# Attention scores from float32 projections on row groups of the array, in place of bf16 splits stacked through DRAM

## Chip, cores and metric

The kernel runs on all 8 cores of one Trainium2 chip. Each core takes one of four batch entries; the two cores of a pair do everything up to the last attention block alike and then each half of its queries. The metric is the device time of the slowest core in microseconds, from profiled and unprofiled executions of one launch.

## Reference

For a batch entry of T = 750 tokens and D = 192 features (cut to what matters):

```python
h = tok(x)                                  # projection, depthwise conv, gates, layer norm
qkv = layernorm(h) @ w_attn.T + b_attn      # 12 heads of 16 features
att = softmax(causal(q @ k.T / 4))          # per head, 750 x 750
h = h + (att @ v) @ w_proj.T + b_proj
h = h + ffn(layernorm(h))                   # three attention "experts" of 64 features, top-2 gate
```

The change touches only the first attention: the projections q and k, the scores, and the row maxima that the softmax subtracts.

## The kernel before

Tokens lie in NT = 6 tiles of P = 125; a half u is HALF = 375 tokens (three tiles). The 12 heads form NG = 3 groups of HG = 4. One list ORDER, written out as a string of lane letters and merged by `merged`, fixes the order of all steps; each engine's program walks it and issues its own part of every step. TensorE runs in that order; it waits for nothing but semaphores. Results go to a ring of 6 PSUM banks (`banks_in_turn`), two more hold the attention accumulators. WARMERS says how many idle bf16 matmuls of 512 columns TensorE issues ahead of a step (L605).

The steps of the first attention:

- `qk` (n, u): projection of 128 of the 384 rows of q and k for half u, float32, two contractions of 96 rows (L567). Three a half.
- `sp`, `pw`, `ld`: each projected value is split into three bf16 parts (ScalarE L861, L867, VectorE L1088, GpSimd L1334). SP's queue writes them to DRAM (L528, L533) and reads them back (L544) as stacks of 6 x 16 = 96 rows for each head, so that one bf16 matmul over 96 rows gives the score to nearly float32. The writes and reads are waited for.
- `s1` (g, u, i, h): scores with queries in the partitions, for query tile i against keys up to it (L670), plus a bf16 mask on the diagonal block over 125 rows (L672). One, two or four heads a step. VectorE takes the row maximum over the keys (L1104, L1106).
- `ms`, `mt`, `md`: the maxima of a group and half, split in two, are transposed (L677), copied by ScalarE, and put as two more rows under the query stacks through DRAM; the key stacks have rows of -1 there.
- `s2` (g, u, i, h): the same scores with keys in the partitions and less the maximum (L688, bf16 over 98 rows). ScalarE takes the exponential (L881), GpSimd clears the diagonal's upper part (`cm`, L1344).
- `pv`: product with the values (L707). Four heads go on four groups of 32 columns of the array, float32, 375, 250 or 125 streamed columns. `ya`, `yt` copy and turn the accumulator.

Other steps between them: `xe`, `cv`, `xz`, `g`, `y` (the token block), layer norms, `v`, `p` (projections by token, L576), and after them the ffn (`n2`, `fk`, `vg`, `sf`, `px`, `pf`, `p2`). A float32 matmul stands as two records in the profile.

Of the kernel before, what the change touches and what calls it, by code (L numbers as in the profile page):

```python
# [29 lines left out]
P, NT = 125, 6  # L30
# [18 lines left out]
QPARTS = (0, 0, 0, 1, 1, 2)  # L49
STACK = DH * len(QPARTS)  # L50
RUNS = ((0, 3), (3, 2), (5, 1))
WL = 128
HTP = HALF + WL - P
# [4 lines left out]
BLOCKS = ((0, 0, 0, 0, 2 * HG), (1, 0, 1, 0, 2 * HG), (2, 0, 1, 2 * HG, HG), (2, DH * HG, 0, 2 * HG, HG))  # L58
SENT = (BLOCKS[:2], BLOCKS[2:])


def stationary(t, h, i):

    c = P * (i % TT)
    return t[:, i // TT, h, c:c + WL]


def s1_heads(i):

    return (4, 4, 2, 2, 1, 1)[i]  # L70


def s2_heads(u, i):

    return 2 if i <= TT * u else 4
# [6 lines left out]
def writes(block):  # L82

    return 2 if block[2] else len(RUNS)


def maxima(u, g):
    return [("s1", g, u, i, h) for i in range(TT * u, TT * u + TT) for h in range(0, HG, s1_heads(i))
            ] + [("ms", g, u), ("mt", g, u), ("md", g, u)]
# [22 lines left out]
def lanes():  # L112
# [34 lines left out]
def merged(turns):  # L147
# [17 lines left out]
    a2&c#bcaBaCba%c2b2cbB$A2Cd2A3fB2feC2eCBg5Eg2DFgl2kjFlkjDG2EiG4hGqG(qiJ2q2jKoKo2po2pIqLoIpLpnk!qpOpO2rOrO  # L165
    PrO!rOsOm!2sO!3O2Js2!4OPt!P!2t!P2t!2tKP2!2PR!4PR!RPM!PQ2!RQo!PRQRQRQ!QRQ!2HRQR!SQS!2Q!3QS!pSqS2uSu!S!2S2
    !2T!T!4T2uL!T!T2OT!Tv!T!u!8z!UxU2VzxyUXNXyY2-+-2Z+Z+,w,W-/:,-.-/*w:.P</);<);=2.:W>2);)?Q)=)?<@)2@>_?[]{_
    ^@{|}|
# [3 lines left out]
BANKS_OF = {"xe": 1, "xz": 2, "y": 2, "nt": 2, "qk": 1, "v": 2, "mt": 1, "yt": 1, "ot": 2, "p": 2, "n2": 2,  # L172
# [3 lines left out]
def banks_of(key):  # L176
    what = key[0]
    if what == "s1":
        return 1 if key[3] == 0 or (key[3] == TT and s1_heads(TT) == 1) else 2
    if what == "s2":  # L180
        return 1 if key[3] == TT * key[2] + TT - 1 else 2
# [41 lines left out]
CONV_BY_POOL = (2,)  # L223
OUTER = (0, 2, 3)


def kind(key):

    what = key[0]
    if what == "cv" and key[1] in CONV_BY_POOL or what == "ws" and key[1] or what in ("sp", "hs") and key[2]:  # L230
        return what + "_pool"
    if what == "px" and key[2] in COPIED_BY_ACT:
        return what + "_act"
    return what
# [5 lines left out]
for _k in ORDER:  # L240
# [5 lines left out]
WARMERS = {('xe', 0, 0): 15, ('xz', 0, 0): 22, ('y', 0): 13, ('qk', 2, 0): 4, ('s1', 2, 0, 0, 0): 35,  # L246
# [6 lines left out]
SPLIT = [k for k in ORDER if k[0] == "qk"]  # L253
# [41 lines left out]
def audio_tower(nc, xt, w96, w128, cols, rows, out):  # L295
    with ExitStack() as ctx:
# [30 lines left out]
        parts = sb("parts", [128, 2, QKT, 3, HTP], BF16)  # L327
        rest = sb("rest", [128, 2, HALF])
        qs = sb("qs", [STACK + 2, 2, H, HTP], BF16)
        ks = sb("ks", [STACK + 2, 2, H, HTP], BF16)  # L330
        minus = sb("minus", [2, HTP], BF16)
        vaug = sb("vaug", [P, NT, H, VS])
        m3 = sb("m3", [P, NG, 2, 2, HG * TT])
        mhi = sb("mhi", [P, NG, 2, HG * TT], BF16)
        mrow = sb("mrow", [2 * HG * TT, NG, 2, P], BF16)
# [55 lines left out]
        def own_turned(e, j):  # L391
# [3 lines left out]

        stackd = {b: nc.dram_tensor(f"stack{b[0]}{b[2]}d", [2, 3 if b[2] else len(QPARTS), DH * b[4], HTP], BF16,
                                    kind="Internal").ap() for b in BLOCKS}
        rowsd = nc.dram_tensor("rowsd", [NG, 2, 2 * HG * TT, P], BF16, kind="Internal").ap()

# [4 lines left out]
        filled = {k: sem(f"filled_{k}") for k in KINDS if k in BANKS_OF or k in ("s1", "s2", "sf", "px", "px_act", "pf", "p2", "pv")}  # L404
        half_done = {k: sem(f"half_done_{k}") for k in KINDS
                     if k in ("cv", "cv_pool", "hs", "hs_pool", "ws_pool", "xz", "qk", "sp", "sp_pool", "qo", "pf")}
# [10 lines left out]
        stack_w = {b: [sem(f"stack_w{b[0]}{b[2]}{n}") for n in range(writes(b))] for b in BLOCKS}  # L417
        stack_r = [[sem(f"stack_r{n}{u}") for u in HALVES] for n in range(len(SENT))]
        rows_w = [[sem(f"rows_w{g}{u}") for u in HALVES] for g in range(NG)]
        rows_r = [[sem(f"rows_r{g}{u}") for u in HALVES] for g in range(NG)]  # L420
        minus_in = sem("minus_in")
# [73 lines left out]
        def _(sp):  # L495
# [9 lines left out]
            for o in (0, HD):  # L505
                for p, e, k, p0, n in WP_ROWS:
                    sp.dma_start(Wp[o + p:o + p + n, e, :], w96[p0:p0 + n, k, O_WP:W96]).then_inc(wp_in, 16)
            for key in ORDER:
                what = key[0]
                if what == "kz":  # L510

                    sp.wait_ge(*done("kz"))
                    sp.dma_start(ks[STACK:STACK + 2].rearrange("p u h c -> p (u h) c"),
                                 minus[:, :].unsqueeze(1).to_broadcast([2, 2 * H, HTP])).then_inc(minus_in, 16)
                elif what == "pw":

                    _, n, u = key
                    sp.wait_ge(*done("kz"))
                    for part, written in enumerate((halfway("qk", n, u), halfway("sp", n, u), done("sp", n, u))):
                        sp.wait_ge(*written)  # L520
                        for block in BLOCKS:
                            tile, p0, side, _, heads = block
                            if tile != n or (side and not part):
                                continue
                            own = parts[p0:p0 + DH * heads, u, tile]
                            if side:
                                a, z_ = ((0, 2), (2, 3))[part - 1]
                                sp.dma_start(stackd[block][u, a:z_].rearrange("r p t -> p r t"), own[:, a:z_]  # L528
                                             ).then_inc(stack_w[block][part - 1], 16)
                            else:  # L530
                                r0, count = RUNS[part]
                                src = own[:, part:part + 1].to_broadcast([DH * heads, count, HTP])
                                sp.dma_start(stackd[block][u, r0:r0 + count].rearrange("r p t -> p r t"), src  # L533
                                             ).then_inc(stack_w[block][part], 16)
                elif what == "ld":

                    _, n, u = key
                    for block in sorted(SENT[n], key=lambda b: b[2]):
                        _, _, side, h0, heads = block
                        for n_read, (r0, count) in enumerate(RUNS[::-1] if side else ((0, len(QPARTS)),)):  # L540
                            if n_read == 0 or count == 3:
                                for landed in stack_w[block][:1] if side and n_read == 0 else stack_w[block]:
                                    sp.wait_ge(landed, 16 * (u + 1))
                            sp.dma_start((qs, ks)[side][DH * r0:DH * (r0 + count), u, h0:h0 + heads].rearrange("p h t -> p (h t)"),  # L544
                                         stackd[block][u, 0:count].rearrange("r (i h) t -> (r i) (h t)", h=heads)
                                         ).then_inc(stack_r[n][u], 16)
                elif what == "md":

                    _, g, u = key
                    sp.wait_ge(*done("mt", g, u))  # L550
                    sp.dma_start(rowsd[g, u], mrow[:, g, u, :]).then_inc(rows_w[g][u], 16)
                    sp.wait_ge(rows_w[g][u], 16)
                    sp.dma_start(qs[STACK:STACK + 2, u, HG * g:HG * (g + 1), 0:HALF],
# [895 lines left out]
```

## Time and profile before

| | |
|---|---|
| Time, median of 3 runs | 195.64 us (193.54, 195.64, 197.44) |
| The profiled execution's own time | 192.85 us |
| Span on its slowest core | 191.1 us (cores: 186.8 to 191.1) |
| Granted TensorE clock | 0.994 to 1.000 on all cores |
| TensorE busy | 176.4 us, 1174 matmul records |
| VectorE, ScalarE, GpSimd busy | 116.7, 95.6, 61.3 us |
| HBM read, written | 7.87 MB, 2.94 MB |

The span is the time from the first to the last instruction of a core; the rest of the device time lies around it. Starts in the trace are counted from the start of the span.

### The profile page before, as it was taken

Reading aid. Unit: us, or ns where it says so; the run is one execution under the profiler, and the core shown is the slowest. Engines: PE = TensorE matmul, PEld = TensorE weight load, DVE = VectorE, ACT = ScalarE, POOL = GpSimd, SP = SyncE. Lnnn points to the kernel's source line nnn. Section 1 sums busy time; section 2 is a strip of 40 time slices with the busy share of each in tenths; the row PEclk is TensorE's granted clock in tenths of the full one; section 3 lists DMA queues with packets and bytes.
Section 4 is the critical chain, followed back from the end, with each engine's and each line's share of the span. In section 5 each row is a group of like instructions: output and inputs, shape, how many; then the busy total and the mean of one; then the engine's idle time right before and its main releaser. Section 6 shows DMA issues by size and latency. Waiting matters only on the chain.

```text
span 191.1 us, 3356 instructions; the slowest of 8 cores (186.8 to 191.1 us)
## 1 busy us (share of the span) xinstructions
PE 176.4 (92%) x1174; PEld 113.0 (59%) x1174; DVE 116.7 (61%) x252; ACT 95.6 (50%) x177; POOL 61.3 (32%) x90
## 2 busy tenths in 40 slices
PE   7999999899999797997899999999999989999990
PEld 2455697799594364752445557443435836757890
DVE  4159985088369746950787879765011452999852
ACT  3056674222451023040267653679895586989730
POOL 5009486611501933050033300061603055093000
PEclk9999999999999999999999999999999999999998
DMA  4999310000069989564021310000000000000001
GB/s 107 197 269 202 116 32 0 0 2 3 0 147 94 175 194 158 59 153 91 6 67 32 85 40 3 3 0 5 1 3 0 2 0 2 0 3 0 3 0 60
DMA packets 8958, 11.06 MB, mean 58 GB/s; under 512 B 1242, under 2 KB 7665, under 8 KB 8942
## 3 DMA queue, kind: packets, MB, share of 16 engines
q1 hardware_dynamic: 8460, 10.44, 27.0%
q10 hardware_dynamic: 482, 0.41, 1.0%
q8 instruction: 10, 0.16, 0.4%
q14 instruction: 6, 0.05, 0.1%
HBM read 7.87 MB, written 2.94 MB: 57 GB/s over the span
## 4 chain that ended last, share of the span: by engine, by line
PE 57%; DMA 13%; DVE 12%; ACT 9%; issue 4%; SPq 2%; POOL 1%; DVEq 0%; ACTq 0%
PE ps L636 10%; PE ps L707 8%; PE ps L567 8%; PE ps L688 7%; PE ps L670 5%; PE ps L605 4%; DMA ks<-stack11d 4%; DMA stack11d<-parts 4%; PE ps L576 4%; DMA ks<-stack21d 3%; PE ps L598 3%; DMA stack20d<-parts 3%; ACT pt L881 2%; PE ps L770 2%; DVE m L1106 2%
## 5 line engine op out<-in xcount | busy, mean ns | idle before, releaser
L881 ACT ACTIVATE pt<-ps 125x750 f32<-125x750 f32 (+2 forms) x42 | 31.7, 796 | 15.7 <-PE ps L688 15.4
L605 PE MATMUL ps<-warm 128*128 128x512 bf16 x130 | 30.2, 379 | 0.0
L670 PE MATMUL ps<-ks,qs 96*128 96x375 bf16 (+2 forms) x108 | 21.4, 288 | 4.3 <-DMA ks<-stack11d 2.6
L1344 POOL TENSOR_SCALAR_AFFINE_SELECT pt<-pt 125x500 f32<-125x500 f32 x18 | 11.2, 634 | 40.1 <-ACT pt L881 40.1
L1104 DVE TENSOR_REDUCE m<-ps 125x1 f32<-125x625 f32 (+1 forms) x24 | 20.3, 870 | 5.5 <-PE ps L672 5.4
L1106 DVE TENSOR_REDUCE m<-ps 125x2 f32<-125x750 f32 (+3 forms) x18 | 17.8, 1020 | 8.8 <-PE ps L672 8.8
L605 PEld LDWEIGHTS ps<-warm 128*128 128x128 bf16 x130 | 12.5, 98 | 13.8 <-issue 0.4
L688 PE MATMUL ps<-qs,ks 98*128 98x375 bf16 (+2 forms) x108 | 19.3, 289 | 1.0 <-DVE m L1104 0.4
L636 PE MATMUL ps<-hs,ws 128*128 128x376 f32 x108 | 19.0, 335 | 0.1
L636 PEld LDWEIGHTS ps<-hs,ws 128*128 128x128 f32 x108 | 18.5, 188 | 0.6 <-issue 0.6
L707 PE MATMUL ps<-pt,vaug 125*32 125x375 f32 (+2 forms) x216 | 17.8, 418 | 0.1
L567 PE MATMUL ps<-nT,W 96*128 96x375 f32 x48 | 16.6, 484 | 1.0 <-ACT nT L855 1.0
L670 PEld LDWEIGHTS ps<-ks,qs 96*128 96x128 bf16 x108 | 8.9, 98 | 12.1 <-issue 6.1
L688 PEld LDWEIGHTS ps<-qs,ks 98*128 98x128 bf16 x108 | 8.0, 98 | 10.5 <-ACT pt L881 4.6
L672 PE MATMUL ps<-mask_q,idb 125*128 125x125 bf16 x72 | 14.2, 219 | 0.0
L567 PEld LDWEIGHTS ps<-nT,W 96*128 96x128 f32 x48 | 8.6, 189 | 6.5 <-issue 1.1
L1291 POOL TENSOR_TENSOR cv<-cv,scaled 128x375 f32<-128x375 f32 (+2 forms) x6 | 6.6, 1098 | 11.6 <-ACT scaled L819 11.3
L1121 DVE RECIPROCAL rl<-ps 125x12 f32<-125x12 f32 x6 | 1.4, 230 | 13.6 <-PE ps L715 13.6
L1325 POOL TENSOR_TENSOR rs<-va,expo 125x3 f32<-125x3 f32 x4 | 3.4, 856 | 19.4 <-DVE va L995 19.4
L845 ACT ACTIVATE tg<-ps 128x750 f32<-128x750 f32 x6 | 4.8, 802 | 8.9 <-PE ps L636 8.9
L1028 DVE SCALAR_TENSOR_TENSOR cv<-ps,Cc,cv 128x375 f32<-128x375 f32 (+2 forms) x12 | 7.2, 606 | 3.1 <-ACT cv L811 2.8
L576 PE MATMUL ps<-W,nT 96*125 96x192 f32 (+1 forms) x48 | 9.0, 340 | 0.0
(162 smaller groups left out, 305.0 us busy)
## 6 DMA issues: line engine op xcount, KB each, us to landing
W<-w_dram SPq DMA_DIRECT2D x3, 384.0 KB, 8.9
qs<-stack00d SPq DMA_DIRECT2D x2, 567.0 KB, 5.7
R<-rows_dram SPq DMA_DIRECT2D x1, 626.5 KB
W<-w_dram SPq DMA_DIRECT2D x1, 600.0 KB, 17.2
stack00d<-parts SPq DMA_DIRECT2D x2, 283.5 KB, 7.0
qs<-stack20d SPq DMA_DIRECT2D x2, 283.5 KB, 3.7
ks<-stack11d SPq DMA_DIRECT2D x2, 283.5 KB, 6.9
W<-w_dram SPq DMA_DIRECT2D x1, 432.0 KB, 11.6
```

The source lines that it names most:

```text
L567: mm = nc.tensor.matmul(d[0:m, 0:z_ - a], W[:, k, o:o + m], src[:, k, a:z_], start=(k == 0), stop=(k == NK - 1))
L576: mm = nc.tensor.matmul(d[0:P, step * t:step * t + width], src[:, k, P * (first + t):P * (first + t + 1)], w[k], start=(k == 0), stop=(k = ...
L605: nc.tensor.matmul(acc[:, 0:BANK], warm[:, 0:128], warm[:, :], start=True, stop=True)
L636: mm = nc.tensor.matmul(d[:, BANK * s:BANK * s + FCUT], gated(wsum[a], n)[:, k, 128 * s:128 * (s + 1)], hsum[b][:, k, u], start=(k == a == ...
L670: nc.tensor.matmul(d[0:WL, c + HALF * v:c + HALF * v + n], q, ks[0:STACK, v, HG * g + h + k, 0:n], start=True, stop=(v < u))
L672: mm = nc.tensor.matmul(d[0:WL, c + P * i:c + P * (i + 1)], idb[0:P, 0:WL], mask_q[:, :], start=False, stop=True)
L688: mm = nc.tensor.matmul(d[0:WL, c:c + HALF - a], stationary(ks, HG * g + h + k, i), qs[:, u, HG * g + h + k, a:HALF], start=True, stop=True)
L707: mm = nc.tensor.matmul(acc[VS * h:VS * (h + 1), o + c:o + HALF], vaug[:, i, HG * g + h, :], heads_pt[:, slot, h, c:HALF], start=(i == 0), ...
L881: ins = nc.scalar.activation(heads_pt[:, n % PSLOTS, h:h + heads, a:HALF], ring(key)[0:P, :].rearrange("p (h c) -> p h c", h=heads)[:, :, ...
L1104: ins = nc.vector.tensor_reduce(dst, ring(key)[0:P, C1:C1 + z0], AX.X, ALU.max)
L1106: ins = nc.vector.tensor_reduce(dst, ring(key)[0:P, :].rearrange("p (h c) -> p h c", h=heads)[:, :, 0:z0], AX.X, ALU.max)
L1344: ins = nc.gpsimd.affine_select(out=diag, in_=diag, compare_op=ALU.is_ge, fill=0.0, base=0, pattern=[[0, HG], [1, P]], channel_multiplier=-1)
```

## The change

Nothing is split and nothing passes through DRAM. The 384 projected rows are laid out in six tiles (group g, q or k) in which head a of the group has partitions 32a to 32a+15; partition 32a+16 is 0 under q and -1 under k, through the bias, and the others do not contribute. So a head's score is a float32 matmul over 32 rows in one of four row groups, and heads of one step run on different row groups and write different banks. The weights for it (`Wq`) are spread by GpSimd (`kz`); four small transfers lay out the bias. The maxima of a group go to columns 32a+16 of `mz`; three transposes (`mt`) and one VectorE add put them into `qT`. The scores of the second half's queries against the first half's keys become steps of their own (`s0`), with a maximum of their own. All of `s0`, `s1`, `s2` is done two heads at a time, or four where 125 columns suffice. ORDER, WARMERS and the banks follow. Also `xz` begins with its second tile, after another order of the conv steps.

```diff
-QPARTS = (0, 0, 0, 1, 1, 2)
-STACK = DH * len(QPARTS)
+QT = 2 * NG
-    return (4, 4, 2, 2, 1, 1)[i]
+    return (4, 2, 2)[d]
 def s2_heads(u, i):
-    return 2 if i <= TT * u else 4
+    return 4 if i == TT * u + TT - 1 else 2
-        m += [[("qk", n, u), ("sp", n, u), ("pw", n, u)] for n in range(QKT)] + [[("ld", n, u)] for n in range(len(SENT))]
+        m += [[("qk", 2 * g, u), ("qk", 2 * g + 1, u)] for g in range(NG)]
-WARMERS = {('xe', 0, 0): 15, ('xz', 0, 0): 22, ('y', 0): 13, ('qk', 2, 0): 4, ('s1', 2, 0, 0, 0): 35,
-           ('nt', 1): 2, ('s1', 0, 0, 2, 2): 5, ('s1', 1, 0, 1, 0): 1, ('mt', 2, 0): 1, ('s1', 0, 1, 3, 0): 22,
-           ('s1', 0, 1, 4, 0): 2, ('s2', 0, 0, 0, 0): 2, ('yt', 1, 1): 1, ('yt', 2, 1): 2, ('ot', 1): 3,
-           ('n2', 1): 3, ('fk', 0, 1): 3, ('sf', 1, 1): 2, ('sf', 2, 1): 6, ('s1', 0, 0, 0, 0): 6}
+WARMERS = {('xe', 0, 0): 15, ('xz', 1, 0): 13, ('y', 0): 13, ('qk', 0, 0): 4, ('s1', 0, 0, 0, 0): 3,
+           ('s1', 0, 0, 1, 2): 1, ('ot', 1): 3, ('n2', 1): 3, ('fk', 0, 1): 4, ('sf', 1, 0): 4}
...
+                    for k in range(NK):
+                        mm = nc.tensor.matmul(d[:, 0:HALF], Wq[:, k, HG * n:HG * (n + 1), :].rearrange("p h c -> p (h c)"),
+                                              nT[:, k, half(u)], start=(k == 0), stop=(k == NK - 1))
...
+                elif what == "s0":
+                    for k in range(2):
+                        r = slice(VS * (h + k), VS * (h + k + 1))
+                        mm = nc.tensor.matmul(d[0:P, BANK * k:BANK * k + HALF], qT[r, g, P * i:P * (i + 1)], kT[r, g, 0:HALF],
+                                              start=True, stop=True)
...
+                    n = P * (i % TT + 1)
+                    for k in range(s1_heads(i % TT)):
+                        r = slice(VS * (h + k), VS * (h + k + 1))
+                        nc.tensor.matmul(d[0:P, BANK * k:BANK * k + n], qT[r, g, P * i:P * (i + 1)],
+                                         kT[r, g, HALF * u:HALF * u + n], start=True, stop=False)
+                    for k in range(s1_heads(i % TT)):
+                        mm = nc.tensor.matmul(d[0:P, BANK * k + n - P:BANK * k + n], idb[0:P, 0:P], mask_q[:, :],
                                               start=False, stop=True)
...
+                    for t in range(TT):
+                        mm = nc.tensor.transpose(d[:, P * t:P * (t + 1)], mz[:, g, u, t, :], idf[0:P, 0:P])
...
+                    for k in range(s2_heads(u, i)):
+                        r = slice(VS * (h + k), VS * (h + k + 1))
+                        mm = nc.tensor.matmul(d[0:P, BANK * k:BANK * k + HALF - a], kT[r, g, P * i:P * (i + 1)],
+                                              qT[r, g, HALF * u + a:HALF * (u + 1)], start=True, stop=True)
...
+                    ins = nc.vector.tensor_tensor(qT[:, g, half(u)], ring(key)[:, 0:HALF], qT[:, g, half(u)], ALU.add)
...
+                    ins = nc.gpsimd.tensor_copy(Wq[:, :, :, 0:DH], W[:, :, O_QK:O_QK + 2 * D].rearrange("p k (x i) -> p k x i", i=DH))
```

The new order, decoded, from the first projection on (step and its indices): qk00 qk10 s10000 s10010 b00 s10012 g11 s10020 s10022 y1 g01 mt00 v0 m01 g21 qk20 fz s20000 s20002 r01 n01 qk30 s20010 s20012 qk40 m11 s11000 cm000 vb0 qk50 s20020 ..., and in the second half, for example: s20120 s0250 pv010 s20122 s0252 ms1 s20130 pv011 s20132 s12130 pv012.

## Rows read from the trace of the kernel before

**Rows 1.** The page: the span and the busy time of each engine.
```profile
span 191.1 us, 3356 instructions; the slowest of 8 cores (186.8 to 191.1 us)
PE 176.4 (92%) x1174; PEld 113.0 (59%) x1174; DVE 116.7 (61%) x252; ACT 95.6 (50%) x177; POOL 61.3 (32%) x90
```

**Rows 2.** Stretches: length, busy PE, PEld, DVE, ACT, POOL (instructions), clock, DMA.
```profile
91.00:144.00 53.00, 50.70 (x454) 25.91 (x455) 33.68 (x58) 35.26 (x52) 13.56 (x20) 1.00 0.09 22
...
49.00:146.50 97.50, 91.01 (x700) 50.96 (x700) 59.31 (x112) 46.64 (x76) 28.88 (x40) 1.00 0.36 65
```

**Rows 3.** Chain that ended last (start, length, what), 54 to 91 us.
```profile
54.34 5.17 DMA stack20d<-parts
...
60.93 5.52 DMA ks<-stack21d
...
74.92 7.28 DMA stack11d<-parts
...
83.09 7.83 DMA ks<-stack11d
```

**Rows 4.** Stretch 49 to 91 us, the warmers of L605 alone.
```profile
49.00:91.00 42.00, 16.69 (x72) 6.96 (x72) 1.00 0.72 122
```

**Rows 5.** Chain, 97 to 101 us: values (L707) and bf16 score pairs.
```profile
97.19 0.77 PE ps L707 x8
...
98.66 0.32 PE ps L688 x2
...
99.55 0.56 PE ps L707 x8
100.11 0.43 PE ps L688 x2
...
100.91 0.35 PE ps L707 x8
```

**Rows 6.** Chain ahead of and behind the attention.
```profile
17.29 4.75 PE ps L605 x22
...
22.14 9.47 PE ps L636 x54
...
49.06 1.51 PE ps L567 x4
...
146.01 0.49 ACT ysb L892
...
148.76 1.26 PE ps L567 x4
```

**Rows 7.** Groups by form: line, engine, tiles, shape, count, busy us, mean ns, idle.
```profile
L567 PE MATMUL ps<-nT,W 96*128 96x375 f32 x48 | 16.6, 484 | 1.0 <-ACT nT L855 1.0
L670 PE MATMUL ps<-ks,qs 96*128 96x375 bf16 x60 | 16.3, 324 | 2.2 <-DMA ks<-stack11d 1.6 <-issue 0.3 <-ACT pt L881 0.2
L672 PE MATMUL ps<-mask_q,idb 125*128 125x125 bf16 x72 | 14.2, 219 | 0.0
L707 PE MATMUL ps<-pt,vaug 125*32 125x375 f32 x120 | 12.4, 489 | 0.0
```

**Rows 8.** The page's costliest groups: exponentials and maxima.
```profile
L881 ACT ACTIVATE pt<-ps 125x750 f32<-125x750 f32 (+2 forms) x42 | 31.7, 796 | 15.7 <-PE ps L688 15.4
...
L1106 DVE TENSOR_REDUCE m<-ps 125x2 f32<-125x750 f32 (+3 forms) x18 | 17.8, 1020 | 8.8 <-PE ps L672 8.8
```

**Rows 9.** Chain at 175 to 180 us, and one stretch as in rows 2.
```profile
175.53 1.33 PE ps L759 x10
...
177.89 1.44 PE ps L770 x24
...
97.19:97.96 0.77, 0.77 (x10) 0.16 (x11) 0.77 (x2) 0.72 (x1) 0.00 (x0) 1.00 0.00 0
```

**Rows 10.** Timeline of GpSimd: start, length, what, idle before it.
```profile
14.56 3.72 POOL L1291 TENSOR_TENSOR cv<-cv,scaled 128x374 f32<-128x374 f32 x3 [10.68 <-ACT scaled L819]
18.24 2.21 POOL L1298 TENSOR_TENSOR ws<-W,ws 128x768 fp32r<-128x768 f32 x1
```

More of the change, by code:

```diff
@@ L178, in banks_of @@
     if what == "s1":
-        return 1 if key[3] == 0 or (key[3] == TT and s1_heads(TT) == 1) else 2
+        return s1_heads(key[3] % TT)
     if what == "s2":
-        return 1 if key[3] == TT * key[2] + TT - 1 else 2
+        return s2_heads(key[2], key[3])
     if what == "p":
@@ L223 @@
 CONV_BY_POOL = (2,)
+COPIED_BY_DVE = ((1, 0), (3, 0), (5, 0))
 OUTER = (0, 2, 3)
@@ L416, in audio_tower @@
         wp_in = sem("wp_in")
[L417 to L421, printed above, removed]
+        blank = sem("blank")
+        bq_in = sem("bq_in")
         stored = sem("stored")
@@ L507, in _ @@
                     sp.dma_start(Wp[o + p:o + p + n, e, :], w96[p0:p0 + n, k, O_WP:W96]).then_inc(wp_in, 16)
+            sp.wait_ge(blank, 2)
+            for a in range(HG):
+                src = cols[:, C_QK:C_FQK].rearrange("(b a i) c -> a i b c", b=2, a=HG)[a]
+                sp.dma_start(bq[VS * a:VS * a + DH], src).then_inc(bq_in, 16)
             for key in ORDER:
                 what = key[0]
[L510 to L553, printed above, removed]
-                                 rowsd[g, u].rearrange("(a h t) c -> a h (t c)", a=2, h=HG)).then_inc(rows_r[g][u], 16)
-                elif what == "st":
@@ L557, in _ @@
+                if what == "st":
                     for j in (0, 2):
@@ L855, in _ @@
                     ins = nc.scalar.activation(dst[:, :, half(u)], pair(ring(key), KH), ACT.Copy)
-                elif what == "qk":
+                elif what == "qk" and key[1:] not in COPIED_BY_DVE:
                     _, n, u = key
-                    act.wait_ge(c_in, 16)
+                    act.wait_ge(bq_in, 16 * HG)
                     act.wait_ge(*full(*key))
-                    nc.scalar.activation(parts[:, u, n, 0, 0:HALF], ring(key)[:, 0:HALF], ACT.Identity,
-                                         bias=Cc[:, C_QK + n:C_QK + n + 1]).then_inc(half_done[kind(key)], 1)
-                elif what == "sp":
-                    _, n, u = key
-                    act.wait_ge(*done("qk", n, u))
-                    nc.scalar.activation(parts[:, u, n, 1, 0:HALF], rest[:, SPLIT.index(("qk", n, u)) % 2, :], ACT.Copy
-                                         ).then_inc(half_done[kind(key)], 1)
+                    ins = nc.scalar.activation((qT, kT)[n % 2][:, n // 2, half(u)], ring(key)[:, 0:HALF], ACT.Identity,
+                                               bias=bq[:, n % 2, n // 2:n // 2 + 1])
                 elif what == "s2":
@@ L1006, in _ @@
             nc.vector.memset(warm[:, :], 0.0).then_inc(warmed, 1)
+            for side in range(2):
+                nc.vector.memset(bq[:, side, :], -float(side)).then_inc(blank, 1)
             nc.vector.memset(vaug[:, :, :, :], 0.0).then_inc(ones, 1)
@@ L1081, in _ @@
                     normalise("n1", 1, hn, h0, key[1])
-                elif what == "qk":
+                elif what == "qk" and key[1:] in COPIED_BY_DVE:
                     _, n, u = key
-                    dve.wait_ge(*halfway(*key))
-                    m = SPLIT.index(key)
-                    if m >= 2:
-                        dve.wait_ge(*done("sp", *SPLIT[m - 2][1:]))
-                    ins = nc.vector.scalar_tensor_tensor(
-                        rest[:, m % 2, :], ring(key)[:, 0:HALF], Cc[:, C_QK + n:C_QK + n + 1], parts[:, u, n, 0, 0:HALF],
-                        ALU.add, ALU.subtract)
-                elif what == "sp" and not key[2]:
-                    _, n, u = key
-                    dve.wait_ge(*halfway(*key))
-                    ins = nc.vector.tensor_tensor(parts[:, u, n, 2, 0:HALF], rest[:, SPLIT.index(("qk", n, u)) % 2, :], parts[:, u, n, 1, 0:HALF],
-                                                  ALU.subtract)
+                    dve.wait_ge(bq_in, 16 * HG)
+                    dve.wait_ge(*full(*key))
+                    ins = nc.vector.tensor_scalar((qT, kT)[n % 2][:, n // 2, half(u)], ring(key)[:, 0:HALF], bq[:, n % 2, n // 2:n // 2 + 1], 1.0,
+                                                  ALU.add, ALU.mult)
+                elif what == "s0":
+                    _, g, i, h = key
+                    dve.wait_ge(*full(*key))
+                    ins = nc.vector.tensor_reduce(m2[:, g, 0, i - TT, h:h + 2],
+                                                  ring(key)[0:P, :].rearrange("p (h c) -> p h c", h=2)[:, :, 0:HALF], AX.X, ALU.max)
                 elif what == "s1":
@@ L1281, in _ @@
             pool.wait_ge(made, N_MADE)
+            nc.gpsimd.memset(mz[:, :, :, :, :], 0.0)
+            then(nc.gpsimd.memset(Wq[:, :, :, :], 0.0))
             for key in ORDER:
```

127 lines of the change are left out of this document (47 added, 80 removed).

## The prediction

> **What bounds the kernel now.** I read the page first for the shares: TensorE is busy 92% of the span, VectorE 61%, ScalarE 50% [rows 1]. That alone would say "TensorE bound", so the next view is the table by stage, and then the chain of waits in order of time. The chain shows two kinds of time after the first projection starts at 49.06 us. Up to about 91 us it runs twice through DRAM: the split parts go out (5.17 and 7.28 us) and the stacks come back (5.52 and 7.83 us) [rows 3]. TensorE looks busy there only because 72 warmers, busy 16.7 us, fill it [rows 4]. From 91 to 144 us the chain is TensorE nearly all the time, and TensorE is busy 50.7 of 53.0 us, at a granted clock of 1.00 (2.4 GHz), while VectorE has 33.7 and ScalarE 35.3 us [rows 2, 5]. So there is slack to win ahead of 91 us and none behind it: whatever is added to TensorE there moves the end.
>
> To add work up I use streamed columns at 2.4 GHz, checked against rows: a bf16 pair of 375 columns takes 0.32 us (2 x 375 / 2.4 = 0.31), four records of a float32 projection of 375 columns take 1.26 us [rows 5, 6]. A float32 matmul is two records, each at two cycles per column: 0.315 us a record, 0.63 us a matmul, four times the bf16 one. With the shapes of [rows 7] and the counts of the code the stretch 49.0 to 146.5 us, 97.5 us long (it ends with the copy of the last attention accumulator [rows 6]), holds: scores 63,000 columns / 2.4 = 26.3 us; warmers 16.9; all else (projections 7.5, 54 token records 8.6, masks 3.8, transposes 2.0, products with values 13.1) 35.0. Sum 78.2 us.
>
> The rest is switches and waits. The products with values use four column groups at once: eight records of 375 columns take 0.77 us where one after the other they would take 2.5, so four tiles do run together; two passes are 0.63, so going into the tiled mode costs 0.14 us. The same comes out of 250 columns (0.56 - 0.42) and 125 (0.35 - 0.21). A bf16 pair right behind such a group takes 0.43 instead of 0.32: 0.11 us to come out [rows 5]. I take 0.12 us a switch; following the order, 42 switches are 5.0 us. That leaves 14.3 us of waits and gaps in the stretch, some 7.5 of them behind 91 us.
>
> The Trainium skill ("TensorEngine Tiling (Array Packing)", Key Properties) says that changing the tiling mode drains TensorE. The 0.14 and 0.11 us above agree. By that rule every change between score, mask and values pays, which speaks against this change; a kernel where only the values paid would save the 10 us worked out below.
>
> **The change, part by part.** Removed: the three-way split (12 ScalarE instructions, 9 of VectorE, 3 of GpSimd), 20 write and 16 read transfers of stacks, 12 of the maxima's rows, the two DRAM waits [rows 3], and nearly all warmers of this stretch (four stay inside it, 0.9 us). VectorE and ScalarE change little: the maxima read the same number of elements in 48 instructions instead of 42, the exponentials likewise 48 for 42, at about 0.8 to 1.0 us for 750 elements [rows 8]; three more adds, nine ScalarE and three VectorE copies of projections take the place of the split. Neither engine comes near 97 us (59 and 47 busy in the stretch [rows 2]); they are not the bound.
>
> Projections: six tiles of 128 rows a half, not three, so 24 more records x 0.315 = +7.5 us. Transposes of the maxima: 18 for 6, each one pass of 125 columns, +0.6. All else is 35.0 + 7.5 + 0.6 + 0.9 of warmers = 44.0 us.
>
> Scores: the same 63,000 columns, now float32 at K = 32, thus 105 us if nothing overlaps. The steps are pairs of heads on two row groups: 60 pairs of 375 columns (18 s0, 12 s1, 30 s2), 24 of 250, 12 quads of 125. No row shows row groups; the nearest are the column groups: four tiles of 375 columns in 0.77 us [rows 5], and, closest to a pair, two tiles of 64 columns: 24 records of 125 columns in 1.44 us, where 24 x 0.104 = 2.5 us would be serial [rows 9]. So pairs run together: 60 x 0.625 + 24 x 0.417 + 12 x 0.208 = 50.0 us. Bounds: 26 us when all four heads of a tile always run together, 105 us when none do.
>
> Two neighbouring steps with different heads can overlap too, if the second finds its two banks free. Along the new order 24 such neighbours stand with no switch between; a full overlap of all saves 14 us, three ring slots of two banks with a 0.8 us evacuation each [rows 8] allow about 8. I take -8.
>
> Switches: each of the 30 s1 steps puts a bf16 mask on the whole array between row-tiled steps, and every projection, transpose and values step switches as well. Along the new order there are 126 switches against 42: 126 x 0.12 = 15.1 us. Bounds 0.10 to 0.14 each: 12.6 to 17.6.
>
> Weight loads: ten transposes, each with a float32 load of 125 columns, take 1.33 us although a pass is 0.05, so loads are paced at about 0.133 us [rows 9]. A pair has four loads, 0.53 us, under its 0.63. If loads for different row groups cannot overlap, the quads (eight loads, 1.06 against 0.21) lose 10 us, the 250 pairs 2.7, and the overlap above goes: up to +20. The column groups put eight loads in 0.16 us together (the TensorE load row of the 0.77 us window [rows 9]), so I take 0 and keep 20 as the bound. The Trainium skill ("TensorE: Matmul & The Clock Gate", LDWEIGHTS) says a load's time goes with its columns, not its rows: 125 / 1.2 = 104 ns, an estimate. By that, quarter-height heads load no faster; no row here shows such a load.
>
> Waits and gaps: 7.5 us behind 91 us today, mostly on evacuations. TensorE will be slower against its readers, and there is no DRAM wait; I take 6, bounds 3 and 15.
>
> Sum: 44.0 + 50.0 - 8 + 15.1 + 6 = 107 us for the stretch, against 97.5: **+9.6 us**.
>
> Ahead of it: the first gated product starts at 22.14 us, when 22 warmers end and the conv results are ready; now 13 warmers, another conv order and the second weight tile first. The warmers would end at 17.29 + 13 x 0.216 = 20.1, but GpSimd's weight part (2.2 us, behind its conv adds that end at 18.3) holds it to 20.5 to 21.5 [rows 6, 10]: -1 us. GpSimd's new memsets lie in its 10.7 us idle time before the conv, its copy of the projection weights (up to 2 us, from the 768-column row) before the gate products, which have slack except for the last; were that cover gone it would cost 2 us. The four small bias transfers on SP queue behind the weights, 25 us before their first reader; SP has nothing else to do before the store. Behind 146.5 us the steps and counts are as before: 0.
>
> Profiled execution: 192.85 + 9.6 - 1 = 201.5 us. The runs shown have a median of 195.64, 2.8 above it; so the predicted time is **204 us**, 4% slower.
>
> **Rivals.**
> 1. Full overlap. Row groups work as independent queues, all 24 neighbours overlap, and gaps shrink to 5: 44.0 + 50.0 - 14 + 15.1 + 5 = 100, so +2.6 - 1: about 197 us, no change that can be told. For it: the code issues a values step head by head, two passes each, and still all four heads run together, so a tile's second pass does not hold up the next tile. Against: banks. The Trainium skill ("TensorE: Matmul & The Clock Gate", Part 3) gives 3.07 times for four row tiles; the trace's 2.5 / 0.77 is 3.2.
> 2. Faster. A head group costs like a values step, because overlap also works across masks and other full-array work, with no drain for row tiles: scores 26 us, switches 42 x 0.12 = 5, gaps 8: 83 us, so -14 - 1: about 181 us; with half of it 188. The single mechanism is that row tiles do not drain; it decides once it saves over 13 us of my 107. Against: 0.11 to 0.14 us at every column switch.
> 3. Loads serialize, or pairs hardly overlap: +20, 222 us or more.
> 4. VectorE's order stalls the first half: reductions stand behind the second half's layer norm; perhaps 3 us, inside the range.
>
> **How the numbers follow.** Forecast case 0.50, rival 1 0.22, rival 2 0.17, rival 3 0.11. The likeliest gives 204; its own range, from the bounds of switches, gaps and overlap, is 197 to 215. To hold 8 in 10 the range goes down to half of rival 2 and up toward rival 3: **188 to 217**. A difference under about 2% can't be told from no change. Faster by over 2% (under 191.7): 0.17. Slower by over 2% (over 199.6): the forecast's most, 0.47, and rival 3: 0.58. Within 2%: 0.25.
>
> **What would show it.** No DRAM step in the chain; s1 starts about 3 us after the first projection. Score pairs of 375 columns start 0.63 to 0.65 us apart, a score step before a mask about 0.35 us more. TensorE busy over 90% from 49 us on, with few warmers; the last accumulator copy at about 155 us instead of 146.5; then 41 us of tail as now. Wrong: pairs at 1.25 us (no concurrency), loads of neighbouring heads 0.13 us apart, four heads in 0.65 us throughout, or an end of attention before 146 us.

## The result and the profile after

The changed kernel takes 208.45 us (208.37 to 208.8), the kernel before on the same chips 194.59 us (a fourth execution, 193.16 us, joins the three known before): a ratio of 1.074, 95% interval 1.065 to 1.084. It is 7% slower; the profiled execution took 208.8 us.

The page of the changed kernel, span and engines, which answer to [rows 1], and what was moved:

```profile
span 207.1 us, 3647 instructions; the slowest of 8 cores (205.8 to 207.1 us)
...
PE 196.6 (95%) x1334; PEld 120.2 (58%) x1339; DVE 116.1 (56%) x251; ACT 94.3 (46%) x174; POOL 62.3 (30%) x88
...
PEclk9999999999999999999999999999999999999998
...
HBM read 4.35 MB, written 0.29 MB: 22 GB/s over the span
```

The traffic through DRAM is gone (2.65 MB less written), no DMA stands in the chain, and TensorE got 20 us more work. The attention stretch, from the first projection to where the last accumulator is turned, as in [rows 2]; the two lines are the same stretch whole and its second part:

```profile
49.10:163.20 114.10, 113.01 (x878) 58.95 (x878) 57.69 (x109) 44.80 (x73) 25.22 (x36) 1.00 0.01 1
...
92.00:163.20 71.20, 70.38 (x605) 34.66 (x605) 31.75 (x57) 34.35 (x55) 13.40 (x20) 1.00 0.01 1
```

114.1 us stand against 97.5 before, with VectorE and ScalarE no busier. That is the whole loss: ahead of the stretch (49.1 us in both) and behind it (43.9 us for 44.6) nothing was lost. The chain shows what it is made of (start, length, what):

```profile
83.70 0.95 PE ps L590 x3
84.65 0.84 PE ps L604 x8
85.49 1.46 PE ps L590 x4
86.94 0.32 PE ps L629 x3
...
123.10 0.83 PE ps L615 x4
123.92 0.26 PE ps L618 x2
124.18 0.83 PE ps L615 x4
125.01 0.26 PE ps L618 x2
125.27 2.00 PE ps L513 x12
127.27 0.83 PE ps L637 x4
128.10 0.63 PE ps L604 x4
128.73 0.77 PE ps L656 x8
```

L590 is the projection, L604, L615, L637 the scores of `s0`, `s1`, `s2`, L618 the mask, L629 the transposes of the maxima, L513 projections by token, L656 the values. Read three things. A pair of 375 columns (x4) right behind another row-tiled step takes 0.63 us, which is two passes of 0.3125: two heads do run together. The same pair behind a mask or a full-array step takes 0.83: 0.20 us for the change, half of it a gap ahead of the step and half a later second pass. And four heads as two neighbouring pairs (L604 x8) take 0.84 us, hardly more than one pair, so neighbours on other row groups overlap in full. The projection L590 takes 1.46 us behind a row-tiled step; before, behind full-array work, it was 1.26 [rows 6]: 0.20 again.

I laid out all TensorE records of both stretches by their starts, with columns / 2.4 GHz as length (twice that for a float32 pass, but not for a transpose), and took what is left uncovered by what stands on either side:

| us | before | after |
|---|---|---|
| covered by stream | 79.1 | 88.4 |
| of it warmers | 16.9 | 0.9 |
| changes of tiling mode (number) | 4.9 (42) | 14.0 (127) |
| gaps inside row-tiled work | none | 5.2 (62) |
| gaps inside full-array and column-tiled work | 13.2 | 6.4 |
| sum | 97.2 | 114.0 |

Real stream grew by 25.3 us, changes by 9.1, row-tiled gaps by 5.2; warmers gave back 16.0 and the full-array gaps 6.8. Of the real stream the scores are 43.3 us now and were 26.2, the values 14.2 and 14.1. Each kind of change costs about the same: from row-tiled scores to a mask 0.09 us, from a mask to row-tiled scores 0.10, into and out of the values 0.09 to 0.10 (behind a transpose it is 0.15). Of the 62 gaps inside row-tiled work 50 are longer than 0.08 us, the median is 0.097; nearly all (55) lie between the first and the second pass of the first step behind a change.

### The profile page after: what moved, and what is told of

The parts are those of the page before. It is cut to its first block, busy times and chain, and to the rows that moved or that the text cites. A ratio compares the mean times of both kernels' runs of the same rounds, so it can differ in the third digit from the quotient of the medians.

```text
span 207.1 us, 3647 instructions; the slowest of 8 cores (205.8 to 207.1 us)
## 1 busy us (share of the span) xinstructions
PE 196.6 (95%) x1334; PEld 120.2 (58%) x1339; DVE 116.1 (56%) x251; ACT 94.3 (46%) x174; POOL 62.3 (30%) x88
## 4 chain that ended last, share of the span: by engine, by line
PE 84%; ACT 5%; DVE 4%; POOL 3%; issue 2%; DVEq 0%; ACTq 0%; POOLq 0%
PE ps L637 13%; PE ps L513 9%; PE ps L615 8%; PE ps L573 8%; PE ps L590 8%; PE ps L656 7%; PE ps L604 5%; PE ps L504 4%; PE ps L618 4%; PE ps L535 3%; PE ps L708 2%; PE ps L719 2%; PE ps L542 2%; POOL cv L1231 2%; DVE hs L985 1%
## 5 line engine op out<-in xcount | busy, mean ns | idle before, releaser
L824 ACT ACTIVATE pt<-ps 125x750 f32<-125x750 f32 (+1 forms) x48 | 33.2, 717 | 30.5 <-PE ps L637 30.5
L637 PE MATMUL ps<-qT,kT 32*125 32x375 f32 (+2 forms) x216 | 30.6, 453 | 0.5 <-ACT pt L824 0.4
L615 PE MATMUL ps<-kT,qT 32*125 32x125 f32 (+2 forms) x144 | 22.4, 415 | 0.2 <-DVE kT L1027 0.2
L1032 DVE TENSOR_REDUCE m<-ps 125x2 f32<-125x750 f32 x18 | 16.5, 936 | 9.4 <-PE ps L604 9.4
L637 PEld LDWEIGHTS ps<-qT,kT 32*125 32x125 f32 x216 | 12.3, 180 | 13.6 <-ACT pt L824 5.5
L573 PEld LDWEIGHTS ps<-hs,ws 128*128 128x128 f32 x108 | 18.4, 188 | 2.3 <-issue 1.8
L656 PE MATMUL ps<-pt,vaug 125*32 125x375 f32 (+2 forms) x216 | 18.6, 420 | 0.2 <-POOL pt L1279 0.2
L1040 DVE TENSOR_REDUCE m<-ps 125x2 f32<-125x500 f32 (+2 forms) x15 | 11.7, 781 | 11.9 <-PE ps L618 11.8
L590 PE MATMUL ps<-nT,Wq 96*128 96x375 f32 x48 | 17.7, 495 | 0.1
L1040 DVE TENSOR_REDUCE mz<-ps 125x2 f32<-125x500 f32 (+2 forms) x15 | 11.8, 784 | 7.1 <-PE ps L618 6.5
L604 PE MATMUL ps<-kT,qT 32*125 32x375 f32 x72 | 13.4, 507 | 0.2 <-ACT pt L824 0.2
L615 PEld LDWEIGHTS ps<-kT,qT 32*125 32x125 f32 x144 | 9.6, 180 | 6.1 <-ACT pt L824 2.0
L618 PEld LDWEIGHTS ps<-mask_q,idb 125*125 125x125 bf16 x72 | 6.4, 136 | 11.2 <-issue 10.5
L590 PEld LDWEIGHTS ps<-nT,Wq 96*128 96x128 f32 x48 | 8.3, 189 | 6.3 <-issue 2.5
L542 PE MATMUL ps<-warm 128*128 128x512 bf16 x46 | 11.1, 384 | 0.2
L618 PE MATMUL ps<-mask_q,idb 125*125 125x125 bf16 x72 | 10.5, 242 | 0.0
L656 PEld LDWEIGHTS ps<-pt,vaug 125*32 125x32 f32 x216 | 4.4, 108 | 9.4 <-issue 6.7
L1231 POOL TENSOR_TENSOR cv<-cv,scaled 128x375 f32<-128x375 f32 (+2 forms) x6 | 6.4, 1067 | 10.4 <-ACT scaled L768 10.1
```

Of the source, the lines that this page charges most:

```text
L542: nc.tensor.matmul(acc[:, 0:BANK], warm[:, 0:128], warm[:, :], start=True, stop=True)
L573: mm = nc.tensor.matmul(d[:, BANK * s:BANK * s + FCUT], gated(wsum[a], n)[:, k, 128 * s:128 * (s + 1)], hsum[b][:, k, u], start=(k == a == ...
L590: mm = nc.tensor.matmul(d[:, 0:HALF], Wq[:, k, HG * n:HG * (n + 1), :].rearrange("p h c -> p (h c)"), nT[:, k, half(u)], start=(k == 0), s ...
L604: mm = nc.tensor.matmul(d[0:P, BANK * k:BANK * k + HALF], qT[r, g, P * i:P * (i + 1)], kT[r, g, 0:HALF], start=True, stop=True)
L615: nc.tensor.matmul(d[0:P, BANK * k:BANK * k + n], qT[r, g, P * i:P * (i + 1)], kT[r, g, HALF * u:HALF * u + n], start=True, stop=False)
L618: mm = nc.tensor.matmul(d[0:P, BANK * k + n - P:BANK * k + n], idb[0:P, 0:P], mask_q[:, :], start=False, stop=True)
```

## Experiments

Times of the kernel before differ from chip to chip (195.32 us where e1 to e4 ran, 197.99 for e5 to e8, 194.52 for e9 to e12); each ratio is against its runs on the same chip. Where a run fell to half TensorE clock, its cores are told apart. A core's span is about 1.7 us shorter than the device time.

**e1, no masks.** The 72 mask matmuls of `s1` are left out; the maxima then include later keys of the diagonal block.

```diff
-                        nc.tensor.matmul(d[0:P, BANK * k:BANK * k + n], qT[r, g, P * i:P * (i + 1)],
-                                         kT[r, g, HALF * u:HALF * u + n], start=True, stop=False)
-                    for k in range(s1_heads(i % TT)):
-                        mm = nc.tensor.matmul(d[0:P, BANK * k + n - P:BANK * k + n], idb[0:P, 0:P], mask_q[:, :],
-                                              start=False, stop=True)
+                        mm = nc.tensor.matmul(d[0:P, BANK * k:BANK * k + n], qT[r, g, P * i:P * (i + 1)],
+                                         kT[r, g, HALF * u:HALF * u + n], start=True, stop=True)
```

> The changed kernel without the 72 mask matmuls of the s1 steps. What the maxima are taken over then includes later keys of the diagonal block; the softmax only needs any shift at or above the true maximum, so the output stays the same function. Theory (the profile after: a change of tiling mode costs 0.11 us and an exposed float32 weight load of 125 columns another 0.10 us): masks 3.75 us of stream, 38 of 127 switches, 16 of 60 row-tiled runs whose first load is exposed, and some more overlap go: 3.75 + 4.2 + 1.6 + 2.5 = 12 us less, about 196.5 us. Rival (switches and loads cost nothing beside other work, only columns count): 3.75 us less, about 204.5 us.

Measured 197.84 us, 10.6 less than the changed kernel, where the masks' columns are 3.75 us. So two thirds of what the masks cost was not their columns. Laid out like the two kernels above, the stretch of e1 is 10.9 us shorter: 3.75 us of mask columns, 2.0 of score stream, as more neighbours overlap, 2.9 at changes (90 for 127), 0.9 in row-tiled gaps and 1.4 in gaps of full-array and column-tiled work. It stays above the kernel before, though by less than 2%: ratio 1.014 (1.009 to 1.019). In its chain the readers come in, which may be where the rest of the expected 12 us went:

```profile
104.39 0.60 ACT pt L821
...
105.97 0.95 DVE m L1029
```

**e8, no masks in the kernel before**, the same edit at its `s1`.

> The kernel before without its 72 mask matmuls, the output the same function as in e1. There a mask stands between full-array matmuls, so no switch and no exposed load goes with it. Theory: only the columns of the half that lies in the TensorE-bound stretch count, 36 x 0.052 = 1.9 us, plus up to as much in shorter waits: 191 to 193 us. Rival (a mask costs its whole latency of 0.2 us): 186 us or less.

Measured 197.67 us against 197.99 for the kernel before on that chip: nothing that can be told, where 2 to 4 us less were expected. In the profiled execution six of its cores also lost the full clock for 3 to 10 us, in or just behind the waits on DRAM. On the two that kept it the stretch to the last accumulator copy was 93.5 and 93.8 us, where the cores of the kernel before had 93.4 to 97.0. So this run gives no price of a mask. The trace of the kernel before has one: a mask between full-array matmuls holds the chain for 0.06 us, hardly more than its 0.052 us of columns.

```profile
96.04 0.22 PE ps L670 x2
96.26 0.06 PE ps L672
```

In the changed kernel a mask cost nearly three times its columns.

**e2, two row groups only.** Heads 2 and 3 are computed from the rows of heads 0 and 1, in all three kinds of score steps.

```diff
-                        r = slice(VS * (h + k), VS * (h + k + 1))
+                        r = slice(VS * ((h + k) % 2), VS * ((h + k) % 2 + 1))
```

> The changed kernel with heads 2 and 3 of a group computed from the rows of heads 0 and 1, on row groups 0 and 1 (the output is not the reference's); every matmul, wait and bank stays. It takes away only the overlap of neighbouring pairs on different row groups and the four-head parallelism of the 125-column quads. Theory: the trace after has 94.1 us of stream at two heads at a time and covers it in 88.4 us, so 5.7 us of overlap; lost, plus the quads (12 x 0.21 = 2.5 us), gives 216 to 217 us. Rival (neighbours hardly overlap, quads are paced by loads): under 210 us.

Measured 219.15 us, 10.7 more (8 expected). The step that took 0.84 us for four heads shows where:

```profile
86.32 1.46 PE ps L604 x8
87.78 1.46 PE ps L590 x4
```

1.46 - 0.84 = 0.62 us is one pair. Laid out as above, the score stream of e2 is 53.7 us for 43.3, which is 10.4 of the 10.7 us. The quads are 2.5 of it, so overlap of neighbours is worth 7.9 us, not the 5.7 that this expectation took: 94.1 us left out that heads of one step start 0.007 us apart, and values and scores each stream a little over 1 us longer by that. One of the four executions took 290.08 us, with four cores at a granted clock of 0.69 to 0.73 and the other four at 216 to 217 us as in the rest.

**e3, one row group**, `r = slice(0, VS)`.

> The changed kernel with every head computed from the rows of head 0 on row group 0 (the output is not the reference's). Theory (pairs really stream side by side at 0.63 us for two heads of 375 columns): the scores need 105 us of stream instead of 44.3, so 60 us more, about 268 us. Rival (loads or the write port already serialize the heads, concurrency is worth little): under 235 us.

Measured 415.53 us. Were two heads no faster together than one after the other, this could be at most the changed kernel with its whole stretch at half clock, 208.8 + 114 = 323 us; so the heads did run together. But the number is not the price of it: TensorE fell to half clock at 56 us, came back for 7 to 20 us, and stayed at half for most of the next 300 us. The clock line of its page, and one stretch inside as in [rows 2] (the clock is the number behind GpSimd's):

```profile
PEclk9999977555555555555555555555555555569999
```

```profile
200.00:300.00 100.00, 100.00 (x273) 53.95 (x272) 16.66 (x32) 14.52 (x21) 4.02 (x6) 0.50 0.00 0
```

TensorE was busy 100.0 of 100 us here and still at 0.50. It had records in flight all the time, the scores on a quarter of its rows. Whether that is the reason is not shown.

**e4, bf16 for the maxima.** GpSimd copies each projected tile to bf16; `s0` and `s1` read the copies, `s2` stays float32.

```diff
+                elif what == "qk":
+                    _, n, u = key
+                    pool.wait_ge(*done(*key))
+                    nc.gpsimd.tensor_copy((qB, kB)[n % 2][:, n // 2, half(u)], (qT, kT)[n % 2][:, n // 2, half(u)]).then_inc(low, 1)
...
-                        mm = nc.tensor.matmul(d[0:P, BANK * k:BANK * k + HALF], qT[r, g, P * i:P * (i + 1)], kT[r, g, 0:HALF],
+                        mm = nc.tensor.matmul(d[0:P, BANK * k:BANK * k + HALF], qB[r, g, P * i:P * (i + 1)], kB[r, g, 0:HALF],
...
```

> The changed kernel with the scores that serve only the maxima (s0 and s1) in bf16: GpSimd copies each projection tile to bf16 and TensorE reads those; s2 stays float32, so the output is the same function. Theory (float32 columns at four times the bf16 time are what the stretch is made of): s0 and s1 stream 6.3 us instead of 25.0; less overlap is lost with it (about 3 us) and 48 loads are shorter (2 us): 17 to 18 us less, about 191 us. Rival (TensorE waits for the evacuations by VectorE and ScalarE anyway, so columns are not the bound): about 202 us or more.

Measured 228.47 us (222.48 in the profiled execution): less stream, 20 us slower. The cores say why (span, mean granted clock):

```profile
core 0: 199.1 us, clock 0.983
...
core 4: 199.2 us, clock 0.983
core 5: 220.5 us, clock 0.863
core 6: 220.8 us, clock 0.863
```

All fell to half clock for 3.4 us at 56 to 58 us and again at 72 to 75 us; cores 0 and 4 came back after 3.4 us, cores 5 and 6 after 54.6 us. The two that came back took 199 us, of which 3.4 are lost to 6.8 us at half clock. That leaves a span of 196 us, 10 to 11 us under the changed kernel's, where 17 to 18 were expected. Neither theory had the clock in it.

**e6, e4 and e1 together.**

> Both e1 and e4 together in the changed kernel: bf16 scores for the maxima and no mask matmuls, the output the same function. Theory (the two costs are separate and add): 208.5 - 12 - 17.5 = 179 us, with 2 to 3 us given back because VectorE's maxima, 0.8 to 0.9 us a step, begin to hold up TensorE: 180 to 183 us, faster than both kernels. Rival (the evacuations become the bound): about 190 us.

Measured 228.97 us, clock 0.81 to 0.88; all cores were at half clock for 51 to 89 us. The sum of two savings came out no faster than either, and says nothing of whether they add.

**e5, bf16 for all scores**: `qT` and `kT` are bf16 tiles, nothing else.

```diff
-        qT = sb("qT", [128, NG, T])
-        kT = sb("kT", [128, NG, T])
+        qT = sb("qT", [128, NG, T], BF16)
+        kT = sb("kT", [128, NG, T], BF16)
```

> The changed kernel with q and k kept in bf16 tiles, so that s0, s1 and s2 all stream bf16 at K = 32 on row groups (the output loses precision; nothing is left out). Steps, switches, banks and waits stay. Theory: 50.0 us of pair stream become 12.5, the overlap of 5.7 us goes with it and exposed loads halve (3 us): 35 us less if TensorE stays the bound; VectorE (58 us busy in a stretch that would be 79) begins to be waited for, 2 to 5 us: 174 to 178 us. Rival (switches and waits, not columns, are the cost): no more than 15 us less, 193 us or more.

Measured 193.0 us (192.7 and 193.3) against 197.99. Its cores:

```profile
core 2: 191.1 us, clock 0.919
core 3: 179.1 us, clock 0.999
core 4: 183.1 us, clock 0.981
core 5: 190.9 us, clock 0.920
```

Same program, same chip: core 3 kept its clock, core 4 lost it for 6.8 us, core 5 for 30.7 us. Half of 30.7 is 15, the spans differ by 11.8 us. In the second execution it was cores 0 and 4 that kept it (179.1 and 179.7 us). On core 3 the attention stretch, between these two lines of its chain, is 87 us instead of 114:

```profile
47.98 2.77 PE ps L590 x8
...
135.32 0.55 PE ps L664 x3
```

It has 57.1 us covered instead of 88.4; the steps, the 127 changes and the order are unchanged. So 31 us of the changed kernel's stretch were what float32 streams more than bf16; where the clock holds, 27 of them come out and 4 turn into gaps at the changes (18.4 us for 14.0). With the 1.7 us outside the span core 3 comes to 181 us, 3 us over the theory's range; the median of 193.0 us is the rival's number, but the clock made it, not the switches.

**e9, e5 with 25 warmers** ahead of full-array steps.

```diff
+WARMERS.update({('mt', 1, 0): 1, ('mt', 2, 0): 1, ('qk', 1, 1): 1, ('v', 1): 1, ('qk', 5, 1): 1, ('mt', 0, 1): 2, ('yt', 0, 0): 2, ('yt', 1, 0): 2, ('yt', 2, 0): 2, ('ot', 0): 2, ('p', 0): 2, ('mt', 1, 1): 2, ('mt', 2, 1): 2, ('yt', 0, 1): 2, ('yt', 1, 1): 2})
```

> e5 with 25 bf16 warmers of 512 columns put ahead of full-array steps of the second half (transposes, projections), 5.3 us of stream. In e5 one core kept a granted clock of 1.00 throughout and took 179.1 us, the other seven fell to half clock for 7 to 31 us around 95 to 126 us and took 183 to 192. Theory (the only thing between these cores is the clock, and it fell after a stretch in which short bf16 passes on two row groups were most of what TensorE did): with full-array work strewn in, all cores hold the clock: 180.8 + 5 = 184 to 187 us, faster than both kernels. Rival (the clock falls for another reason, or the warmers are too few): still 190 us or more, with half-clock stretches in the profile.

Measured 188.56 us against 194.52: ratio 0.974 (0.965 to 0.982). It is faster than both kernels; whether by more than 2% than the kernel before is not clear. In the profiled execution seven cores held the clock:

```profile
core 0: 183.6 us, clock 1.000
core 1: 183.0 us, clock 0.999
core 2: 186.7 us, clock 0.975
```

Core 2 lost it for 6.8 us at 123 us and is 3.7 us longer than core 1, about half of 6.8. The 5.3 us of idle work lengthened the cores that held the clock, from 179.1 us in e5 to 183, and shortened the slowest, from 191.6 to 186.7: the clock was what separated the cores of e5. But e5 ran on another chip, where the kernel before took 3.5 us more, and its ratio, 193.0 / 197.99 = 0.975, is hardly different; so it is not shown that the warmers made the program faster. Its scores are bf16 at 16 features without the split, so it gives up the precision that both kernels pay for.

**e10, e9 without masks.**

> e9 and the masks left out as in e1. Theory (masks and their switches are a separate cost, 11 us in the changed kernel where TensorE was the bound; here VectorE and ScalarE hold a part of it back): 6 to 8 us less than e9, 177 to 181 us if the clock holds. Rival (with 72 full-array matmuls less, the clock falls again): 190 us or more.

Measured 191.78 us over four executions: two at 186.5 and 186.7 us, ratio 0.962 (0.952 to 0.972), and two at 196.9 and 197.8, each with one core at a clock of 0.89 to 0.90. Even at 186.7 all cores lost the clock somewhere, for 3 to 10 us. Both theories are half right: some 2 us less than e9, where 6 to 8 were expected, and the clock falls again.

**e11, e6 with 36 warmers.**

> e6 (bf16 only for the maxima, no masks, scores of s2 in float32, the same function as the reference) with 36 warmers, 7.7 us, from the first half on, where e6 fell to half clock at 57 and again at 72 us for 48 to 78 us. Theory (at full clock e6 would take about 183 us): 187 to 192 us. Rival (the warmers are too few against pairs on two row groups): half-clock stretches stay, over 200 us.

Measured 214.81 us, clock 0.91 to 0.98: 14 us less than e6 (on another chip), and not held. The rival's case; too few or in the wrong places, which is not told apart.

**e7, the kernel before without its way through DRAM.** Nothing is written or read back; the stacks are zeroed once, TensorE waits for the split instead, and 57 warmers go.

```diff
-                        pe.wait_ge(stack_r[g // 2][v], 16 * (len(RUNS) + 1))
+                        for n in ((0, 1), (2,))[g // 2]:
+                            pe.wait_ge(*done("sp", n, v))
...
-                    pe.wait_ge(rows_r[g][u], 16)
...
+                    pe.wait_ge(*done("mt", g, u))
...
```

> The kernel before without its way through DRAM: the stacks and the rows of maxima are neither written nor read back (the score matmuls run on zeroed stacks, so the output is not the reference's), TensorE waits for the split and the transposed maxima instead, and the 57 warmers of two places that filled the wait are left out. The bf16 score matmuls, the split, the order and all else stay. Theory: this is the gain side of the change, by itself: 16.9 us of warmers and 6.4 us of waits ahead of 91 us, less what then becomes due: 17 to 20 us less, 175 to 178 us. Rival (the layer norm chain of the second half holds the stretch anyway, the trip was mostly hidden): 185 us or more.

Measured 198.19 against 197.99 us, ratio 1.004: no gain. Two things spoil it: GpSimd's zeroing held up the conv, so the first projection came at 56 us instead of 49, and the clock was at half for 3 to 7 us at 25 us and for 10 to 17 us from 68 us on, where warmers had stood.

**e12, e7 mended**: zeroing shared with VectorE, 35 of the warmers kept.

> e7 again (the kernel before without its way through DRAM, zeroed stacks, output not the reference's), mended in two things that made e7 unreadable: the stacks are zeroed by two engines at once as float32 words, where GpSimd alone took 15 us and delayed the conv; and the 35 warmers ahead of the first score step stay, since e7 fell to half clock at 68 us for 10 to 17 us. Only the 22 warmers ahead of the second half's scores are left out. Theory (the gain side of the change): the second transpose comes at 68 us as before, behind it 48.6 us of stream, 42 switches of 0.11 and 8 to 9 us of gaps are left, so the attention ends at 130 instead of 146.5 us: 16 us less, 177 to 180 us. Rival (other waits take the trip's place): 188 us or more.

Measured 188.08 against 194.52 us, ratio 0.970 (0.964 to 0.976): 6.4 us, not 16. Its chain names what stands where the DRAM stood:

```profile
57.43 0.89 DVE stats L1057 x3
...
63.04 0.86 POOL rs L1328
63.93 3.59 DVE hn L1001 x2
67.56 0.72 PE ps L593 x4
68.30 0.80 ACT nT L856
```

The second half's layer norm holds TensorE to 69 us, then its projections and split to 85 us, in an order that was laid out around the DRAM wait. The gain of leaving out the trip, with the old order, was thus near 6 us, not 16 to 20. That is not the gain side of the change: with its new order the changed kernel has TensorE busy 42.6 of the 42.9 us up to 92 us and almost no warmers, and the table above has 22.8 us given back.

## Why the prediction held, and where it was off

The direction and the mechanism held: slower, because TensorE is the bound behind 91 us and gets more work than the DRAM wait had hidden. 208.45 us against 204, inside 188 to 217. That the number came so near is in part luck: for the profiled execution the sum was 201.5 us and 208.8 were measured, and 2.8 us added for another reason covered a part of what was missing. Of the signs named, the DRAM steps went and pairs are 0.63 us apart, but a pair with its masks takes 0.45 us more than one without (0.35 said), and the last accumulator copy came at 162.5 us, not at 155. Term by term, for the stretch (107 us said, 114.0 found):

- *Other work, 44.0:* it was 45.1. Projections took their 48 records; the values stream 14.2 us and not 13.1, as their four heads start 0.007 us apart.
- *Scores, 50.0 at two heads together:* as said, but for 1.2 us of such offsets. Pairs are 0.63 us apart, e3 is far above, e5's core 3 is down by the float32 share.
- *Overlap, -8:* -7.9 by e2. It is complete where two neighbours run at once (0.84 us for four heads); all 24 would have been 14. Scores and overlap together: 43.3 for 42.0.
- *Switches, 126 x 0.12 = 15.1:* 127 for 14.0.
- *Waits and gaps, 6:* this term was mis-sized. They were 11.6: 6.4 in full-array and column-tiled work, and 5.2 in row-tiled work, for which nothing was put in. What was missed is the first weight load behind each change. I had rightly found that loads of different groups go together, and took 0; but "together" is not "hidden". The 0.14 and 0.11 us that I had read were at 32-column loads and at bf16 ones. A float32 load of 125 columns behind a change shows another 0.10 us, on row-tiled steps and on full-array float32 work alike (it is half of 0.83 for 0.63 and of 1.46 for 1.26; the change itself is the other half). The loads' own records have it too: behind a change the second float32 load starts 0.104 us behind the first of its row group, at 84.577 and 84.681 us. The first of several bf16 masks shows 0.05 (0.105 us to the next, with 0.052 of columns). The Trainium skill ("TensorE: Matmul & The Clock Gate", LDWEIGHTS) has a load go with its columns whatever its rows, for 125 columns 125 / 1.2 = 104 ns, an estimate; the 0.097 us found for float32 fit it. The 0.05 us of the bf16 masks are half of it, and for bf16 the measured time decides. I had quoted the page's time and left it out of the sum.
- *Ahead of it, -1:* wrong, it was 0. The first gated product came at 22.16 us (22.14 before), not at 20.5 to 21.5, and after 12 records it stood until 24.63 us. Both times it waited for conv results, which pass GpSimd's adds (to 18.99 us), ScalarE and VectorE one after the other, not for GpSimd's weight part. Behind it the loss shrinks: the next product starts at 38.22 us, 0.1 us later than before.

```profile
22.16 2.29 PE L573 MATMUL ps<-hs,ws 128*128 128x376 f32 x12 [1.37 <-ACT hs L788]
24.63 7.43 PE L573 MATMUL ps<-hs,ws 128*128 128x376 f32 x42 [0.17 <-DVE hs L985]
```

- *The step to the median, +2.8:* the changed kernel has none (208.8 profiled, 208.45 median).

Of the rivals, full overlap was right in kind, but came to 7.9 of its 14 us; "row tiles do not drain" fell with the 0.09 us between each row-tiled step and its mask, and with e1; serial loads fell with 0.84 us for four heads; a first half stalled by VectorE's order fell with TensorE busy 42.6 of 42.9 us there. What no rival had is the clock. Here it did not matter, as the granted clock stayed at 1.00 in the stretch, but every experiment with bf16 scores on row groups ran into it, and so did e3 with float32 on one. e1, which only took the masks away, did not. The slack ahead of 91 us was there to win, and the new order won it; with the old order e12 puts it at 6 us.

The change lost because four quarters of the array at four times the stream are at best even with bf16 over 96 rows, and mostly two quarters were used at a time: 17 us more of score stream. With 7.5 us more of projections, 9.1 of changes and 5.2 of first loads that is more than the 22.8 us that warmers and other gaps gave back.

What stays open: how a profitable float32 version would be laid out (pairs placed so that neighbours always differ in row groups, masks put together) was not tried; nor what makes the clock fall, and why e4 and e6 fell further than e5, which has less work still.

## What to carry to other kernels

Count the changes of tiling mode as instructions of their own: about 0.11 us each here, plus the first weight load when it is wide and float32 (another 0.10). So a small full-array matmul (a mask) between tiled ones costs nearly three times its columns, and concurrency of tiles pays only where the order puts different groups side by side. Before taking work off TensorE, look at what its clock does without it: where e7 left out 57 warmers of the wait, TensorE was at half clock for 10 to 17 us behind it, and with 35 of them back, in e12 (on another chip, and with the zeroing shared), only one core was, for 3.4 us.

## What the runs showed of the hardware

- Four float32 matmuls over 32 rows each, on four row groups and four banks, took 0.84 us with the entry; two took 0.83, four on two groups 1.46.
- A change between full-array, column-tiled and row-tiled work left TensorE without stream for 0.09 to 0.10 us, whichever way (0.15 behind a transpose). Behind it the first weight load was not hidden: 0.10 us for 125 float32 columns, 0.05 for 125 bf16 columns (the masks).
- TensorE can be busy all the time and still at half clock: 100.0 of 100 us busy at 0.50 in e3, on one row group. With float32 on two groups at a time (the changed kernel, and e2 in three of its four executions) it stayed at 1.00; with bf16 on the same groups (e5) seven of eight cores fell for 7 to 31 us.
- Of one program on one chip, one core held the clock and others did not (e5: 179.1 to 191.6 us), and in the next execution it was two other cores. The slowest core sets the time of such a kernel.
